# A block of experts, a state-space layer and experts again: expert rows summed on TensorE, routing tables in bf16, small routing operations merged or moved

### What does this kernel compute?

```python
def experts(x):                                   # x: the normalised rows
    h = x + layer_norm(x, g1, b1) @ attn_w.T
    t = layer_norm(h, g2, b2)
    top_vals, top_idx = top_k(t @ gate_w.T, 2)
    rw = softmax(top_vals)                        # weights of the two experts
    out = sum(rw[k] * (silu(t @ gate[e].T) * (t @ up[e].T)) @ down[e].T
              for k, e in enumerate(top_idx))     # row by row
    return h + out

x = x + 0.5 * experts(layer_norm(x))
x = x + mamba(layer_norm(x))
x = x + 0.5 * experts(layer_norm(x))
```

### What does the change do?

The one-hot tables are laid out with eight tiles' entries side by side, and all operands of their comparisons are bf16: the counting numbers come from a table `counted` that GpSimd writes ahead of time. GpSimd's product `tile_plane` becomes a product on VectorE. Several small operations are merged or write integers directly, and ScalarE copies the logits out of PSUM.

The weighted sum moves to TensorE: ScalarE makes, in the loop over tiles, one diagonal matrix of 128x128 for each tile of rows and choice (32 in all), and TensorE accumulates `ident @ x + half_ident @ hid + diag @ rows` in PSUM, in banks 2, 3, 6 and 7. The norm that follows measures the sums in PSUM, and ScalarE (in the last stage, ScalarE and VectorE in turn) copies them to x. The order of some steps at the start of the state-space layer changes with it.

```diff
-            def tile_plane(r):
-
-                pool.wait_ge(high_ready, r + 1)
-                g.tensor_tensor(high_of[:, :, 1, :], high_hot[:],
-                                iota_lane[:, 0:NA].unsqueeze(2).to_broadcast([P, NA, STEPS]), ALU.mult)\
-                    .then_inc(tile_plane_ready, 1)
+            def count(r):
+
+                if r == 1:
+                    pool.wait_ge(pool_read_done, len(POOL_READS))
+                g.iota(counted, [[1, P], [0, GC]], base=0, channel_multiplier=0, allow_small_or_imprecise_dtypes=True)\
+                    .then_inc(counted_ready, 1)
...
# ScalarE
+                def take_logits(g):
+                    eng.wait_ge(logits_ready, NG * r + g + 1)
+                    s.activation(logits[:, GT * g:GT * (g + 1), :].rearrange("p t e -> p (t e)"), bank[:, 4 + g, 0:GT * NE], ACT.Copy)\
+                        .then_inc(logits_taken, 1)
...
+                def diag_of(c):
+                    ins = s.activation(diag[:, c, :], ident[:], ACT.Copy, scale=w[:, c // NT, c % NT:c % NT + 1])
+                    if c == NA - 1:
+                        ins.then_inc(diag_ready, 1)
...
                     silu(base + n)
                     if n + W_RING < STEPS:
                         weights(n + W_RING)
+                    if n == 2:
+                        eng.wait_ge(weights_ready, r + 1)
+                        s.activation(half_ident, ident[:], ACT.Copy, scale=0.5)
+                    if 3 <= n < 3 + NA:
+                        diag_of(n - 3)
+
+            def keep(r, g):
+
+                eng.wait_ge(summed_ready, NG * r + g + 1)
+                s.activation(x[:, GT * g:GT * (g + 1), :].rearrange("p t d -> p (t d)"), bank[:, SUM_BANK[g], :], ACT.Copy)                    .then_inc(x_kept, 1)
...
             std_of(MAMBA_LN, 0)
+            keep(0, 0)
             std_of(MAMBA_LN, 1)
+            keep(0, 1)
             turned_3(0)
             std_of(MAMBA_LN, 2)
-            turned_3(1)
+            keep(0, 2)
             std_of(MAMBA_LN, 3)
+            keep(0, 3)
             eng.wait_ge(mamba_in, MAMBA_LOADS)
             begin_conv(0)
+            turned_3(1)
...
# TensorE
+            def residual(r, g):
+
+                if g == 0:
+                    pe.wait_ge(mul_done, STEPS * (r + 1))
+                    pe.wait_ge(diag_ready, r + 1)
+                if g == 2:
+                    pe.wait_ge(in_taken, STEPS * (r + 1))
+                now = slice(GT * g, GT * (g + 1))
+                for weight, src in ((ident[:], x), (half_ident, hid)):
+                    t.matmul(bank[:, SUM_BANK[g], :], weight, src[:, now, :].rearrange("p t d -> p (t d)"),
+                             start=(src is x), stop=False, skip_group_check=True)
+
+            def add_experts(r, g):
+                pe.wait_ge(y_back[g], 16 * TOPK * (r + 1))
+                for k, src in ((0, normed), (1, x0)):
+                    for j in range(GT * g, GT * (g + 1)):
+                        ins = t.matmul(summed(j), diag[:, k * NT + j, :], src[:, j, :],
+                                       start=False, stop=(k == TOPK - 1), skip_group_check=True)
+                ins.then_inc(summed_ready, 1)
...
             ffn(0)
+            for g in range(NG):
+                residual(0, g)
+            for g in range(NG - 1):
+                add_experts(0, g)
...
             turn_group(MAMBA_LN, 0)
+            add_experts(0, NG - 1)
             u_project(0)
             turn_group(MAMBA_LN, 1)
+            turn_group(MAMBA_LN, 2)
             u_project(1)
-            turn_group(MAMBA_LN, 2)
             z_project(0)
...
             ffn(1)
+            for g in range(NG):
+                residual(1, g)
+            for g in range(NG):
+                add_experts(1, g)
...
# VectorE
-                    dve.wait_ge(logits_ready, NG * r + g + 1)
-                    settle(v.tensor_copy(logits[:, now, :].rearrange("p t e -> p (t e)"), bank[:, 4 + g, 0:GT * NE]))
+                    dve.wait_ge(logits_taken, NG * r + g + 1)
...
-                    settle(v.tensor_copy(topf[:, now, :], topi[:, now, 0:2]))
-                    full = [P, GT, NE]
-                    for k in range(TOPK):
-                        ins = v.tensor_tensor(hot[:, k, now, :], iota8[:].unsqueeze(1).to_broadcast(full),
-                                              topf[:, now, k:k + 1].to_broadcast(full), ALU.is_equal)
-                    settle(ins)
+                    full = [P, TOPK, GT, NE]
+                    settle(v.tensor_tensor(hot[:, :, now, :], iota8[:].unsqueeze(1).unsqueeze(1).to_broadcast(full),
+                                           topi[:, now, 0:TOPK].rearrange("p t k -> p k t").unsqueeze(3).to_broadcast(full),
+                                           ALU.is_equal))
...
-                for k in range(TOPK):
-                    ins = v.tensor_tensor(hot[:, k], hot[:, k], place[:], ALU.mult)
-                settle(ins)
-                settle(v.tensor_reduce(slot[:], hot[:].rearrange("p k t e -> p (k t) e"), mybir.AxisListType.X, ALU.add))
-                settle(v.tensor_copy(slot_i[:, 0, :], slot[:]))
+                settle(v.tensor_tensor(hot[:], hot[:], place[:].unsqueeze(1).to_broadcast([P, TOPK, NT, NE]), ALU.mult))
+                with nc.allow_low_precision("whole numbers"):
+                    settle(v.tensor_reduce(slot_i[:, 0, :], hot[:].rearrange("p k t e -> p (k t) e"), mybir.AxisListType.X, ALU.add))
...
-                settle(v.tensor_copy(slot_f[:], slot_i[:, 1:3, :]))
-                settle(v.tensor_tensor(high_hot[:], iota_lane[:, 0:STEPS].unsqueeze(1).to_broadcast([P, NA, STEPS]),
-                                       slot_f[:, 1, :].unsqueeze(2).to_broadcast([P, NA, STEPS]), ALU.is_equal))
-                dve.sem_inc(high_ready, 1)
-                v.tensor_scalar(high_of[:, :, 0, :], high_hot[:], lane[:, 0:1], None, ALU.mult)
+                settle(v.tensor_copy(slot_h[:], slot_i[:, 1:3, :]))
+                dve.wait_ge(counted_ready, r + 2)
+                full = [P, NG, STEPS, GC]
+
+                def of_slots(t):
+
+                    return t.rearrange("p (g c) -> p g c", g=NG).unsqueeze(2).to_broadcast(full)
+
+                settle(v.tensor_tensor(high_hot[:], counted[:, 0:STEPS, :].unsqueeze(1).to_broadcast(full), of_slots(slot_h[:, 1, :]),
+                                       ALU.is_equal))
+                v.tensor_scalar(high_of[:, 0], high_hot[:], lane[:, 0:1], None, ALU.mult)
+                v.tensor_tensor(high_of[:, 1], high_hot[:], of_slots(tile_h[:]), ALU.mult)
                 for g in range(NG):
-                    now = slice(g * NA // NG, (g + 1) * NA // NG)
-                    v.tensor_tensor(low_hot[:, now, :], iota_lane[:].unsqueeze(1).to_broadcast([P, NA // NG, P]),
-                                    slot_f[:, 0, now].unsqueeze(2).to_broadcast([P, NA // NG, P]), ALU.is_equal)\
-                        .then_inc(hot_ready, 1)
+                    v.tensor_tensor(low_hot[:, g], counted, slot_h[:, 0, GC * g:GC * (g + 1)].unsqueeze(1).to_broadcast([P, P, GC]),
+                                    ALU.is_equal).then_inc(hot_ready, 1)
...
-                v.scalar_tensor_tensor(out=x[:], in0=hid[:], scalar=0.5, in1=x[:], op0=ALU.mult, op1=ALU.add)\
-                    .then_inc(x_halved, 1)
...
-            def combine(r, g):
-
-                dve.wait_ge(y_back[g], 16 * TOPK * (r + 1))
-                for k, src in ((0, normed), (1, x0)):
-                    for j in range(GT * g, GT * (g + 1)):
-                        ins = v.scalar_tensor_tensor(out=x[:, j, :], in0=src[:, j, :], scalar=w[:, k, j:j + 1],
-                                                     in1=x[:, j, :], op0=ALU.mult, op1=ALU.add)
-                    settle(ins)
-                dve.sem_inc(x_ready, 1)
...
-            for g in range(NG):
-                combine(0, g)
-                measure(MAMBA_LN, g, x)
-                if g > 0:
-                    normalise(MAMBA_LN, g - 1, x, normed)
-            normalise(MAMBA_LN, NG - 1, x, normed)
+            def measure_summed(g):
+                dve.wait_ge(summed_ready, g + 1)
+                measure(MAMBA_LN, g, summed)
+
+            def normalise_kept(g):
+                dve.wait_ge(x_kept, g + 1)
+                normalise(MAMBA_LN, g, x_of, normed)
+
+            measure_summed(0)
+            normalise_kept(0)
+            measure_summed(1)
+            measure_summed(2)
+            normalise_kept(1)
+            measure_summed(3)
+            normalise_kept(2)
+            normalise_kept(3)
...
-            for g in range(NG):
-                combine(1, g)
+            for g in range(0, NG, 2):
+                dve.wait_ge(summed_ready, NG + g + 1)
+                v.tensor_copy(x[:, GT * g:GT * (g + 1), :].rearrange("p t d -> p (t d)"), bank[:, SUM_BANK[g], :])                    .then_inc(x_ready, 1)
```

More of the change, by code:

```diff
@@ L31 @@
 NA = TOPK * NT
+GC = NA // NG
 RING = 4
@@ L98, in macaron @@
```

(106 more changed lines are left out.)

### Where does the old version spend its time?

The page is one execution under the profiler, slowest core; times in us unless marked ns, Lnnn a source line. Parts: engine busy times, 40 slices in busy tenths (PEclk is TensorE's granted clock), DMA queues, the critical chain, the costliest instruction groups (busy, mean ns, idle before and its releaser), DMA issues.

```text
span 609.3 us, 11014 instructions
## 1 busy us (share of the span) xinstructions
PE 469.8 (77%) x3478; PEld 423.0 (69%) x3478; DVE 419.6 (69%) x917; ACT 368.7 (61%) x660; POOL 326.3 (54%) x242
## 2 busy tenths in 40 slices
PE   3634999999906956898889879896561799999960
PEld 2523999999903525787778767785461699999960
DVE  7995444444449979999899898894989344444425
ACT  4513666666504899989889888861730566666610
POOL 1014777777320004999997887881002677677630
PEclk9855999999967996889798797798755699999995
DMA  8610111112050021344333422310920111111206
GB/s 302 254 40 22 44 46 48 42 50 47 21 138 1 9 80 42 95 106 102 105 86 94 107 77 88 102 37 17 396 70 1 40 44 50 40 47 51 40 21 193
DMA packets 34153, 48.69 MB, mean 80 GB/s; under 512 B 5870, under 2 KB 22579, under 8 KB 33330
## 3 DMA queue, kind: packets, MB, share of 16 engines
q1 hardware_dynamic: 29106, 38.66, 20.9%
q0 software_dynamic: 4992, 9.32, 5.9%
HBM read 40.36 MB, written 8.52 MB: 80 GB/s over the span
## 4 chain that ended last, share of the span: by engine, by line
PE 50%; DVE 31%; issue 6%; ACT 6%; DMA 4%; POOL 1%; SPq 0%; DVEq 0%; POOLq 0%; ACTq 0%
PE bank L794 24%; PE bank L805 11%; DVE hid L1283 4%; PE bank L924 3%; DVE stats L1033 3%; DVE x L1208 3%; PE bank L956 2%; PE bank L931 2%; DVE actT L1283 2%; DVE aT L1283 2%; DVE down_w L1283 2%; DVE normed L1044 2%; PE bank L784 2%; DVE dtu L1142 1%; PE bank L975 1%
## 5 line engine op out<-in xcount | busy, mean ns | idle before, releaser
L1167 DVE TENSOR_TENSOR actT<-bank,sg 128x512 f32<-128x512 f32 x78 | 53.9, 691 | 118.3 <-PE bank L794 115.4
L421 POOL DMA_INDIRECT rows<-t_rows,source x78 | 82.2, 1054 | 52.8 <-issue 26.1
L794 PE MATMUL bank<-tT,x 128*128 128x128 f32 x832 | 106.2, 283 | 1.7 <-DVE tT L1174 1.7
L794 PEld LDWEIGHTS bank<-tT,x 128*128 128x128 f32 x832 | 101.2, 199 | 3.1 <-DVE tT L1174 3.1
L429 POOL DMA_INDIRECT y_rows<-y_row,dest x78 | 79.1, 1015 | 41.0 <-DVE y_row L1182 21.2
L676 ACT ACTIVATE up_w<-gate_w,y_row 128x256 f32<-128x256 f32 x192 | 81.3, 495 | 6.9 <-PE bank L924 6.8
L556 ACT ACTIVATE sg<-bank 128x512 f32<-128x512 f32 x78 | 46.6, 597 | 61.9 <-PE bank L794 61.9
L805 PE MATMUL bank<-down_w,actT 128*128 x624 | 82.6, 275 | 0.1
L924 PE MATMUL bank<-ident,up_w 128*128 128x128 f32 x384 | 59.1, 306 | 23.4 <-DVE hid L1283 7.2
L805 PEld LDWEIGHTS bank<-down_w,actT 128*128 128x128 f32 x624 | 75.8, 192 | 0.4 <-issue 0.4
L924 PEld LDWEIGHTS bank<-ident,up_w 128*128 128x128 f32 x384 | 50.8, 160 | 27.9 <-issue 27.9
(11 more groups left out here) (183 smaller groups left out, 1006.6 us busy)
## 6 DMA issues: line engine op xcount, KB each, us to landing
c_row<-bc_rows SPq DMA_DIRECT2D x48, 256.0 KB, 3.3
gate_w<-in_gate_w SPq DMA_DIRECT2D x2, 2048.0 KB, 8.7
up_w<-in_up_w SPq DMA_DIRECT2D x2, 2048.0 KB, 13.1
down_w<-in_down_w SPq DMA_DIRECT2D x2, 2048.0 KB, 17.8
normed<-bc_rows SPq DMA_DIRECT2D x16, 256.0 KB, 4.3
t_rows<-normed SPq DMA_DIRECT2D x2, 1024.0 KB, 5.3
normed<-y_rows SPq DMA_DIRECT2D x8, 256.0 KB, 4.5
x<-y_rows SPq DMA_DIRECT2D x8, 256.0 KB, 5.4
```

Of the source, the lines that this page charges most:

```text
L421: g.indirect_dma_start(out=rows[:, b, :], out_offset=None, in_=t_rows, in_offset=bass.IndirectOffsetOnAxis(ap=source[:, n:n + 1], axis=0), ...
L794: ins = t.matmul(bank[:, 2 * k + m % 2, bass.ts(i, P)], w_now[n % W_RING][:, k, bass.ts(i, P)], tile[:, n % TILES, :], start=True, stop=True)
L1167: v.tensor_tensor(actT[:, m % 2, :], bank[:, 2 + m % 2, :], sg[:, m % 2, :], ALU.mult).then_inc(mul_done, 1)
```

### How fast was the old version?

| | |
|---|---|
| time, median of 3 | 607.74 us (606.31 to 608.8) |
| the profiled execution: its own time | 611.07 us |
| the profiled execution: span of the trace | 609.3 us |
| mean granted TensorE clock, share of full speed | 0.853 |
| PE (TensorE matmul) busy | 469.8 us (77%), 3478 instructions |
| DVE (VectorE) busy | 419.6 us (69%), 917 instructions |
| ACT (ScalarE) busy | 368.7 us (61%), 660 instructions |
| POOL (GpSimd) busy | 326.3 us (54%), 242 instructions |
| a step of the loop over tiles, start to start in the chain of waits | 2.79 us |
| the first rows of the read-back after the first loop have landed | 175.9 us from the span's start |

### Did it help?

The kernel now needs 2.5% less time.

The changed kernel takes 592.30 us (median of four, 591.92 to 592.92), the kernel before 607.02 us in the same comparison (605.96 to 608.8). The ratio is 0.9747, with a 95% interval of 0.9721 to 0.9773: 14.7 us less. 590 had been forecast, 583 to 599.

A forecast was written before the change was run, and what follows sets the result against it. VectorE was taken to bound both routing and both summing stretches, TensorE the tile loop between; savings of 15 (routing), 3 (first sum) and 1 (last sum) made 19, so 589 us. Predicted 590 us, 583 to 599 in 8 of 10 cases.

The forecast's parts named there:

- 15 for the routing with its gather: Routing in both expert layers: table operations, small operations and the halving of x together save 7.6 us each time, 15 in all.
- 4 for the sums: Weighted sums moved off VectorE: 3 us saved in the first sum and 1 in the last.
- Tables, 4.4 us a layer forecast: Routing: VectorE's table operations fall from 8.9 to 4.5 us, comparisons with bf16 operands side by side taking about half.
- the forecast's reason: Routing tables: the lane product takes 0.45 us because it is free of GpSimd's product beside it.
- Small operations, 2.7 us a layer forecast: Routing: some 16 small operations at 0.17 us each leave VectorE's chain, saving 2.7 us.
- The halving of x, 0.5 us a layer forecast: It runs beside GpSimd's first gather, which may become shorter without it; 0.5 us counted each time.
- The sums, 3 and 1 us forecast: First sum: 2.3 us a group off VectorE, 3 counted; last sum: TensorE products replace VectorE's groups, saving 1.
- The diagonals in the loop, nothing forecast: Tile loop: 0.34 us each on ScalarE, about 2.2 us of work in a step of 2.79; no time counted.
- The feared 611 us: Tile loop: 64 diagonals delay the SiLUs and are paid in full, 22 us; slower overall had chance 0.03.

### Why was the prediction right, and where its terms were off?

The time, 592.3 us, lies in the forecast range and near its centre, 590. The main cause of the 14.7 us is that the two stretches whose end VectorE had set, the routing and the weighted sums, became shorter in both expert layers: with the routing half of the change alone the kernel took 599.67 us (8.2 less than before), with the sums alone 600.92 (6.9 less, of which the traces put 2.6 down to shorter first gathers). The forecast had added up 19 us, 15 for the routing with its gather and 4 for the sums. By the traces the first gave 9.9, 5.3 less than its terms, and the second 5.2, 1.2 more. That the two errors cancel in part is luck.

**Tables, 4.4 us a layer forecast: right for VectorE, wrong for the kernel.** VectorE's table operations take 4.5 us from the first's start to the last's end, where they took 8.8. The comparisons, whose operands are now all bf16 and lie side by side, give 2.8 of it: four of 1024 entries take 2.49 us instead of 4.62, one of 1248 takes 0.81 instead of 1.46. The Trainium skill's VectorE: DVE Perf Modes, in The perf-mode tier table, gives two-tensor operations the double rate in bf16 and the single rate in fp32; the trace agrees nearly, with 1.8 to 1.9 times the rate. With bf16 operands of which one repeats an entry along each row, the product with the tile's number took 1.45 us where it takes 0.80, so the type alone does not do it. The product with the lane's number gives 2.1: it takes 0.55 us instead of 2.61 and no longer runs beside a product on GpSimd. That this is why was the forecast's reason and is not shown, since its layout changed too. The product with the tile's number, new on VectorE, takes 0.80 back.

What the forecast left out is that the layout that suits VectorE spreads the moving operand (the one that TensorE streams) of TensorE's 32 products with the tables: it reads every eighth entry, 16 bytes apart. A product then takes 0.147 us from start to start instead of about 0.06, the 32 end at 46.4 us, and VectorE waits 1.8 us for them in each layer. With the moving tables laid out by pairs, 4 bytes apart, products ran at 0.073 us at the same granted clock (0.50), the wait was gone and the kernel took 589.02 us. The stationary operand (the one that TensorE holds) stayed 16 bytes apart in that run, so it isn't what held TensorE. The Trainium skill's SBUF — State Buffer (Door 1: The DMA port swizzle) says that the memory serves lines of 16 bytes and needs two accesses to one line for full speed; the moving operand's two layouts, 0.147 and 0.073 us, agree with that. The same note's remark that a bf16 operand may step by 8 for free does not agree, since 8 entries are these 16 bytes.

**Small operations, 2.7 us a layer forecast: mostly not on the chain any more.** Twelve of the sixteen lie in the choice of experts, which ended only 0.5 us earlier. VectorE is done sooner there, and then waits for the logits of the last group, which TensorE, granted 1.2 GHz (0.50) in this stretch, delivers no sooner than before: they end 33.6 us from the start, against 33.5 in the kernel before. The step that failed is taking every VectorE operation off the sum without asking what was the next to end just behind it. From the ranks to the plan the stretch became 3.1 us shorter, and that holds both the tables' net gain and the other four operations.

**The halving of x, 0.5 us a layer forecast: 1.3.** The mechanism was right and the size too small. With the halving computed again beside the first gather and nothing else changed, the gather took 2.36 us instead of 1.18, the first gate product started 1.3 us later, and the kernel took 595.48 us against 592.30. The Trainium skill's GPSIMD Engine Reference, Specifications, says that GpSimd shares its memory interfaces with VectorE and contends with operations that have two inputs there; the halving is one, and the traces agree.

**The sums, 3 and 1 us forecast: 3.7 and 1.5 by the traces.** Right in kind: VectorE's additions are off the chain of waits, and the return of the rows ends last in their place. Why the first gave a little more than was counted is not shown. TensorE kept 2.4 GHz (1.00) through the first sum, where it had 0.61 before, and the clock came with the sums: with them alone it was 1.00 too, with the routing alone 0.60. The first projection of the state-space layer then took 1.88 us instead of 3.78, but in the kernel before VectorE's work, and not this projection, ended last there.

**The diagonals in the loop, nothing forecast: nothing.** 64 of them took 0.39 us each on ScalarE, and the second loop took 112.2 us before and after. The feared 611 us didn't come.

**What the pair of traces shows beyond that is most likely not the change.** Their spans differ by 18.8 us, of which 3.1 fall in the state-space layer behind the projections, where both kernels have the same code. In the eight traces of this case that stretch took 219.4 to 222.4 us in five and 224.2 to 224.5 in three. Those three executions, the one of the kernel before among them, were 2.6 us or more slower than the median of their kernel; one of the three, the run whose moving tables were written in rows with gaps (602.79 us), has its sums on TensorE like the changed kernel. Since the other two are those with the sums on VectorE, a small help from the sums is not excluded. The granted clock differs between short and long, here 0.89 in that run and 0.91 in the run with the tables by pairs:

```profile
195.30:419.80 224.50, 186.98 (x1193) 152.02 (x1191) 197.66 (x132) 186.75 (x331) 158.59 (x68) 0.89 0.30 77
```

```profile
189.20:408.60 219.40, 180.64 (x1193) 147.22 (x1191) 197.27 (x132) 186.62 (x331) 158.57 (x68) 0.91 0.30 79
```

VectorE's busy time is 197.7 and 197.3 us in the two, TensorE's 187.0 and 180.6. Why one execution gets more of the faster clock than another is left open.

### What carries over to other kernels?

A layout that doubles one engine's rate is read by another: before counting the gain, ask how far apart the entries lie for the reader, and price the reader's work by it. Between the extremes there may be a layout that serves both; here pairs kept most of VectorE's gain, and TensorE's products no longer held it. And when operations are taken off a chain, look for what ends just behind them: here about 2 us of small operations (twelve at 0.17) were worth 0.5, because the last logits came no sooner: in the kernel before TensorE had them ready 0.4 us before VectorE took them up.

### What was not expected of the hardware?

VectorE's writes of single bf16 entries 156 bytes apart were very slow: 1248 of them took 2.83 us with one input tensor and 5.58 with two, 2.3 and 4.5 ns each, where the same operations writing side by side took 0.55 and 0.80 us.

TensorE's moving operand at 16 bytes from entry to entry cost 0.147 us for 78 columns (granted clock 0.50), at 4 bytes and side by side 0.073 (there the large table's pace, 0.62 us for eight products, may have been the limit); the stationary operand at 16 bytes showed no such cost.

A VectorE comparison with bf16 operands in pairs took 1.25 us for 1248 entries when one operand's pairs lay 16 bytes apart, and the product with all pairs side by side 0.80.
